# Routing 18 full expert tiles before the last attention batch ends, in a fused token, attention and expert kernel

### Which function is being tuned?

```python
h = concatenate([tok_ref(x, W, b, cls_token, pos_emb), txt], axis=1)       # 4 x 549 x 256
h = h + attn_ref(layernorm(h), w_q, w_k, w_v, w_o)                         # 16 heads of 64, causal
h = h + ffn_ref(layernorm(h), router, gating, up, down)

def ffn_ref(x, router_DE, gating_EDF, up_EDF, down_EFD):                   # D=256, E=8, F=512
    probs = softmax(x @ router_DE)
    weights, indices = top_k(probs, 2)
    norm_weights = softmax(weights)
    full_weights_BTE = sum(one_hot(indices) * norm_weights[..., None], axis=2)
    fuse = silu(x @ gating_EDF) * (x @ up_EDF)                             # per expert
    return einsum('BTED,BTE->BTD', fuse @ down_EFD, full_weights_BTE)
```

### What does the change do?

The tokens of the first three batches (15 of the 20 token groups) are routed in steps of VectorE between the head pairs of the fourth batch. Of each expert's tokens there only whole tiles of 128 are taken, 18 tiles in all (PRE); their map is made by 30 products among the O products of the last batch. The row number is given to the map as two small parts and the weight as two float32r parts, so that the map's products are float32r with four planes and not float32 with two. The other 24 tiles (POST) hold what is left and the fourth batch; they are routed by VectorE in steps behind each of the first expert tiles, with a map of 40 products behind tiles 11 and 13, and run through the experts from the last to the first, so that experts 3 to 0 are loaded a second time. The first 18 tiles add into two result planes without waiting for one another (a row's second choice goes into the second plane); then one DMA adds the second plane to the first, and the other 24 tiles add one after the other as before. The weights of experts 0 to 2 are loaded in the first block, where the ring now shares its memory with tensors of attention. At the start of the kernel the half-shifted copy of the image patches is read from DRAM directly and no longer copied from the first one, and some loads and the second patch product come in another order.

```diff
-NTILE = (2 * NTOK + E * (SLOT - 1)) // SLOT
+NPRE = (B - 1) * NT
+PRE = -(-(2 * (B - 1) * T - E * (SLOT - 1)) // SLOT)
+POST = (2 * NTOK - PRE * SLOT + E * (SLOT - 1)) // SLOT
+NTILE = PRE + POST
+FAR = 64.0 * SLOT
+MERGED = -(-(B - 1) * T // 16) * 16
...
+    def top(self, to):
+        v = self.nc.vector
+        self.link(v.tensor_reduce(self.r[:, to, :], self.pr, AX.X, ALU.max))
+        self.link(v.tensor_tensor(self.eq, self.pr, self.spread(self.r[:, to, :]), ALU.is_equal))
+
+    def pick(self, k):
+        v = self.nc.vector
+        self.link(v.tensor_tensor(self.eq, self.eq, self.ahead.unsqueeze(1).to_broadcast([128, self.n, E]), ALU.mult))
+        self.link(v.tensor_reduce(self.r[:, 7, :], self.eq, AX.X, ALU.max))
+        self.link(v.tensor_tensor(self.one_hot[:, k, :, :], self.eq, self.spread(self.r[:, 7, :]), ALU.is_equal))
...
+        if p == 4 and last:
+            units += [("C", 0)]
...
-    units += [("O", i) for i in range(NT)]
+    units += [("O", i) for i in range(2)] + ([("M", 0)] if last else []) + [("O", i) for i in range(2, NT)]
...
+        def gather(pool, t):
+
+            pool.indirect_dma_start(
+                out=xg[:, t % NG, :], out_offset=None, in_=x2rows[0:SPARE + (B - 1) * T if t < PRE else ROWS, :],
+                in_offset=bass.IndirectOffsetOnAxis(ap=row[:, t:t + 1].bitcast(U32), axis=0)
+            ).then_inc(xg_in[t % NG], 16)
...
                             for ch in range(CH):
-                                sp.dma_start(
-                                    px[ch * P:(ch + 1) * P, g, 64 * side + 1:64 * side + T0, :].rearrange(
-                                        "y (r q) d -> y r (q d)", r=G),
-                                    x[2 * g + side, ch].rearrange("(r y) w -> y r w", y=P)).then_inc(px_in[g], 16)
-
-                    def shift_images(g):
-
-                        sp.wait_ge(px_in[g], 16 * 2 * CH)
-                        flat = px[:, g, :, :].rearrange("k s d -> k (s d)")
-                        sp.dma_start(flat[KP:2 * KP, 0:COLS * P - DX], flat[0:KP, DX:COLS * P]).then_inc(px_shifted[g], 16)
+                                rows = x[2 * g + side, ch].rearrange("(r y) w -> y r w", y=P)
+                                for half in range(2):
+                                    at = half * KP + ch * P
+                                    into = px[g][at:at + P, 64 * side + 1:64 * side + T0, :].rearrange("y (r q) d -> y r (q d)", r=G)
+                                    sp.dma_start(into[:, :, 0:IMG - half * DX],
+                                                 rows[:, :, half * DX:IMG]).then_inc(px_in[g], 16)
...
+                    sp.wait_ge(unit_ready, frames[B].is_ready(("K", NPAIR - 1)))
+                    load_expert(sp, ring, 0)
+                    sp.wait_ge(we_in, 32)
+                    sp.sem_inc(we_ready, 1)
+                    load_expert(sp, ring, 1)
+                    sp.wait_ge(we_in, 64)
+                    sp.sem_inc(we_ready, 1)
+                    sp.wait_ge(unit_ready, frames[B].is_ready(("M", 0)))
+                    sp.wait_ge(y_ready, B * NPAIR)
+                    load_expert(sp, ring, 2)
+                    store_batch(B - 1, True)
...
+                    def loads():
+
+                        pool.wait_ge(tile_hot_made, 1)
+                        pool.wait_ge(weigh_made, 1)
+                        for h in range(2):
+                            pool.wait_ge(turn_ready[h], (B * NPAIR - 1) * NTURN)
+                        for k in range(2):
+                            for a, of in enumerate(((id_hi, id_two)[k], id_lo, pieces[:, 0, k, :], pieces[:, 1, k, :])):
+                                nc.gpsimd.tensor_tensor(load_a[:, k, :, a, :], tile_hot_a[:, k, :, :],
+                                                        of[:, 0:NPRE].unsqueeze(2).to_broadcast([128, NPRE, PRE]),
+                                                        ALU.mult).then_inc(load_made, 1)
...
+                            loads()
                             rstd_of(norm_no(b, 1, last), 0, NT - 1)
                             rstd_of(norm_no(b, 1, last), NT - 1, NT)
+                            pool.wait_ge(x2_out, 32 * (B - 1))
+                            for k in range(2):
+                                pool.wait_ge(es_out[k], 16 * PIECES)
+                            pool.wait_ge(row_made, 1)
+                            pool.wait_ge(plane_out, 32)
+                            for t in range(NHEAD):
+                                gather(nc.gpsimd, t)
...
+                    def count_pre(fr):
+                        u = ("C", 0)
+                        claim(fr, u)
+                        pe.wait_ge(consts, 2)
+                        pe.wait_ge(chosen_made, 1)
+                        flat = chosen_a.rearrange("p k e -> p (k e)")
+                        n = NPRE * E
+                        nc.tensor.matmul(work[:, fr.banks[u][0], 0:n], tri, flat, start=True, stop=True)
+                        nc.tensor.matmul(work[:, fr.banks[u][0], n:2 * n], ones, flat, start=True, stop=True
+                                         ).then_inc(unit_ready, 1)
+
+                    def map_pre(fr):
+                        pe.wait_ge(hot_made, 8)
+                        pe.wait_ge(load_made, 8)
+                        pe.wait_ge(y_done, 1 + B * NPAIR)
+                        for k in range(2):
+                            for n in range(NPRE):
+                                mm = nc.tensor.matmul(y_text[:, 0:4 * PRE], lane_of_place(k, n),
+                                                      load_a[:, k, n, :, :].rearrange("p a t -> p (a t)"),
+                                                      start=(k + n == 0), stop=(k * n == NPRE - 1))
+                        mm.then_inc(unit_ready, 1)
...
+                    def pre_step(fr, p):
+
+                        if p == 0:
+                            for k in range(2):
+                                dve.wait_ge(es_out[k], 16 * PIECES)
+                            dve.wait_ge(xhat_free, B)
+                            dve.wait_ge(unit_free, fr.is_free(("L", B - 2)))
+                            pre.shift().then_inc(exp_asked, 1)
+                        elif p == 1:
+                            dve.wait_ge(consts, NCONST)
+                            dve.wait_ge(valid_made, 2)
+                            dve.wait_ge(exp_given, 1)
+                            pre.scale()
+                            pre.top(1)
+                            pre.pick(0)
+                            pre.drop()
+                        elif p == 2:
+                            pre.top(4)
+                            pre.pick(1)
+                            pre.differ().then_inc(pair_asked, 1)
+                            pre.choose().then_inc(chosen_made, 1)
+                            split_ids()
...
+                            link(nc.vector.tensor_tensor(sums_a, full_a.unsqueeze(1).to_broadcast([128, E, E]), lower_e, ALU.mult))
+                            link(nc.vector.tensor_reduce(span_a[:, 0, :], sums_a, AX.X, ALU.add))
+                            link(nc.vector.tensor_tensor(span_a[:, 1, :], span_a[:, 0, :], full_a, ALU.add))
+                            link(nc.vector.tensor_scalar(span_a, span_a, float(PRE), None, ALU.min))
+                            link(nc.vector.tensor_tensor(taken, span_a[:, 1, :], span_a[:, 0, :], ALU.subtract))
...
+                            nc.vector.tensor_tensor(tile_hot_a, slot_f[:, 0, :, :].unsqueeze(3).to_broadcast([128, 2, NPRE, PRE]),
+                                                    tiles[:, 0:PRE].unsqueeze(1).unsqueeze(1).to_broadcast([128, 2, NPRE, PRE]),
+                                                    ALU.is_equal).then_inc(tile_hot_made, 1)
...
+                    def pre_lanes(k):
+
+                        if k == 0:
+                            dve.wait_ge(unit_ready, frames[B].is_ready(("K", NPAIR - 1)))
+                        for kk, lo, hi, one_, two_ in LANES:
+                            if kk == k:
+                                for a, z, t in ((lo, lo + 4, one_), (lo + 4, hi, two_)):
+                                    nc.vector.tensor_tensor(t[:, 0:z - a, :], slot_f[:, 1, k, a:z].unsqueeze(2).to_broadcast([128, z - a, SLOT]),
+                                                            lanes.unsqueeze(1).to_broadcast([128, z - a, SLOT]), ALU.is_equal
+                                                            ).then_inc(hot_made, 1)
...
+                    def pre_rows(fr):
+
+                        dve.wait_ge(unit_ready, fr.is_ready(("M", 0)))
+                        link(nc.vector.tensor_copy(map_a, y_text[:, 0:4 * PRE].rearrange("p (a t) -> p a t", a=4)))
+                        dve.sem_inc(unit_free, 1)
+                        nc.vector.tensor_tensor(share2[:, 0:PRE], map_a[:, 2, :], map_a[:, 3, :], ALU.add)
```

(197 more changed lines are left out.)

550 lines of the change are left out of this document (330 added, 220 removed).

### What does the profiler show before the change?

The page is one execution under the profiler, slowest core; times in us unless marked ns, Lnnn a source line. Parts: engine busy times, 40 slices in busy tenths (PEclk is TensorE's granted clock), DMA queues, the critical chain, the costliest instruction groups (busy, mean ns, idle before and its releaser), DMA issues. The chain is left out here.

```text
span 903.1 us, 18204 instructions
## 1 busy us (share of the span) xinstructions
PE 812.8 (90%) x6272; PEld 657.9 (73%) x6272; DVE 534.8 (59%) x1564; ACT 409.3 (45%) x1156; POOL 375.9 (42%) x460
## 2 busy tenths in 40 slices
PE   4899999999999999999999999883579999999992
PEld 3667777887777797777787777672568877788882
DVE  1677777666777665777675676645814444344441
ACT  1357767516777714777641766620013322222320
POOL 1046566304665503576420534501524444455542
PEclk8899999999999999999999999995559999999997
DMA  9503333112343203334201000005754566633334
GB/s 225 175 16 126 130 106 118 60 62 94 118 132 110 100 1 132 106 110 137 84 35 51 2 1 2 2 1 190 279 174 94 152 167 184 187 60 59 60 42 117
DMA packets 57327, 90.34 MB, mean 100 GB/s; under 512 B 5974, under 2 KB 27080, under 8 KB 57192
## 3 DMA queue, kind: packets, MB, share of 16 engines
q1 hardware_dynamic: 49176, 78.16, 26.1%
q0 software_dynamic: 8064, 11.02, 7.3%
HBM read 53.11 MB, written 37.68 MB: 101 GB/s over the span
## 5 line engine op out<-in xcount | busy, mean ns | idle before, releaser
L415 POOL TENSOR_TENSOR prob<-prob,share 128x549 f32<-128x549 f32 (+4 forms) x288 | 187.1, 684 | 178.4 <-DVE share L959 178.4
L746 ACT ACTIVATE prob<-prob,low 128x549 f32<-128x549 f32 (+4 forms) x320 | 168.8, 530 | 101.9 <-DVE low L953 101.9
L953 DVE CUSTOM_DVE_ANT_0 prob<-work,mask 128x552 f32<-128x552 f32 (+4 forms) x320 | 134.4, 458 | 42.0 <-PE work L551 41.8
L1272 POOL DMA_INDIRECT ysum<-yb,row x42 | 66.5, 1584 | 109.8 <-DMA ysum<-yb,row 77.8
L611 PE MATMUL y_text<-shared,v_mem 128*64 128x512 f32 (+4 forms) x640 | 101.0, 427 | 1.0 <-DVE shared L984 0.9
L423 POOL TENSOR_TENSOR shared<-shared,es_hi 128x512 fp32r<-128x512 f32 x48 | 52.3, 1111 | 80.8 <-ACT es_hi L777 80.8
L488 PE MATMUL work<-xhi,weights_a 128*128 128x276 f32 x256 | 78.4, 306 | 7.0 <-DVE low L953 6.4
L727 ACT ACTIVATE qk_hi<-work 128x552 fp32r<-128x552 f32 x64 | 40.4, 632 | 86.2 <-PE work L490 86.2
L582 PE MATMUL turned<-ident,prob 128*128 128x128 f32 x448 | 72.2, 292 | 5.8 <-POOL prob L415 5.8
L490 PE MATMUL work<-xhi,weights_b 128*128 128x276 f32 x256 | 75.0, 293 | 0.0
L489 PE MATMUL work<-xlo,weights_a 128*128 128x276 f32 x256 | 74.9, 293 | 0.0
(11 more groups left out here) (203 smaller groups left out, 2022.9 us busy)
## 6 DMA issues: line engine op xcount, KB each, us to landing
ring<-wsplit SPq DMA_DIRECT2D x16, 1536.0 KB, 9.9
wsplit<-es_hi SPq DMA_DIRECT2D x48, 256.0 KB, 2.7
wsplit<-shared SPq DMA_DIRECT2D x48, 256.0 KB, 3.2
shared<-_L_ffn_kernel_gating_EDF SPq DMA_DIRECT2D x16, 256.0 KB, 2.7
shared<-in_L_ffn_kernel_up_EDF SPq DMA_DIRECT2D x16, 256.0 KB, 2.8
shared<-in_L_ffn_kernel_down_EFD SPq DMA_DIRECT2D x16, 256.0 KB, 2.9
out<-ysum SPq DMA_DIRECT2D x1, 2196.0 KB, 8.9
acc<-in_txt SPq DMA_DIRECT2D x4, 512.0 KB, 9.1
```

The lines of the kernel that those rows point to most:

```text
L415: nc.gpsimd.tensor_tensor(rows, rows, share[0:SIZE[i], p % 2, i, h:h + 1].to_broadcast([SIZE[i], SEEN[i]]), ALU.mult).then_inc(norm_done, 1)
L746: nc.scalar.activation(rows, rows, ACT.Exp, scale=-1.0, bias=low[0:SIZE[i], p % 2, i, h:h + 1], accum_out=total[0:SIZE[i], p % 2, i, h:h + ...
L953: nc.vector.tensor_tensor_reduce(dst, src, m, 1.0, 3.0e38, ALU.add, ALU.min, low[rows, p % 2, i, h:h + 1]).then_inc(unit_free, 1)
```

### How long did it take before?

| | before |
|---|---|
| time, median of 3 | 907.31 us (905.71 to 908.28) |
| profiled execution, time and span | 904.82 us, span 903.1 us |
| TensorE products (PE) busy | 812.8 us, 90% |
| VectorE (DVE) busy | 534.8 us, 59% |
| ScalarE (ACT) busy | 409.3 us, 45% |
| GpSimd (POOL) busy | 375.9 us, 42% |
| mean granted TensorE clock | 0.937 of full speed |
| HBM read, written | 53.11 MB, 37.68 MB |

### What did the forecast say?

TensorE was taken to bound the kernel on both sides of one routing hole; 907.3 us less 43 and 1.5, plus 7.6, 4, 3, 2 and 1, gave 880.4, said as 879 us, 8 times in 10 between 866 and 892.

### What happened to the run time?

Faster: a run takes 1.6% less time than it did.

The changed kernel takes 890.52 us (median of 4 runs, 888.09 to 891.98), the kernel before 906.51 us in all its runs by then (904.61 to 908.28): ratio 0.984, 95% interval 0.9806 to 0.9873. It is faster by 1.6% (14.5 us of 907.31) by this ratio, and by 16.0 us between the two medians, where 28 us were forecast. The profiled executions differ by 13.2 us in span.

The account below looks back on a forecast made before the run.

Parts of the forecast that it names:

- The hole: Between attention and expert tiles, 621.22 to 665.58 us: TensorE's 44.4 us there nearly all leave the path, 43 us off.
- The merge and the four weight loads: On GpSimd and DMA beside the expert tiles: chained additions had waited without stopping TensorE, so only 1 us more.
- The sum: Whole kernel: 907.3 - 43 + 7.6 + 4 + 3 + 2 + 1 - 1.5 = 880.4 us, said as 879.
- The way named by which the time could end above the kernel before: Held-back additions and VectorE's steps stop TensorE, 20 us more each: about 919 us; slower by over 0.3%: 0.04.
- The routing steps in attention: VectorE's routing work in the attention block, in lumps of some 4 us, can hold TensorE up: 4 us added.
- The map among the output products and the row arithmetic: Behind the second output product: map products 3.2 us; table writes and row arithmetic delay the last norm 2 us.
- The routing in the first 18 tiles: In the expert tiles: VectorE's routing steps can hold TensorE up, 3 us added, beside 4.4 us of map products.
- The start: At the kernel's start the 4.7 us wait for shifted patches goes, but other loads bound it: 1.5 us off.

### Why was the prediction wrong?

The direction was right and the size was not: 879 us was forecast and 890.5 measured. That lies at the upper end of the range of 866 to 892 (by the ratio of 0.984 it is 892.8 us, just above), and the gain is 14.5 to 16 us where 28 were expected. Point by point:

- **The hole** between attention and the expert tiles, of which 43 us were to go. It went: TensorE had stood from 621.2 to 665.6 us but for the map's products, and in the changed kernel the second block starts at 633.9 us and turns its first tile 0.3 us later. This step held.
- **The merge and the four weight loads, priced at 1 us together, is the step that failed.** They cost 21.9 us against a kernel without either: leaving out the merge alone gave 878.6 us, the four loads alone 876.6, both 868.6. The reasoning was that the additions before had waited 77.8 us for one another without stopping TensorE. The total says nothing of the room left, and the second half was not so: in the kernel before TensorE had already stopped four times for gathered rows among its tiles, 3.9 us in sum. A step of the chain of additions takes 4.6 us (3.9 to land and 0.7 until the next starts) and a tile on TensorE 4.87, so a chain that has fallen behind catches up only 0.3 us a tile. The merge stopped it for 11.3 us, and the loads stretched single additions from 3.9 to 7.5 to 8.7 us. GpSimd issues a tile's gather behind an earlier tile's addition, so gathers went out late, and beside the merge and the loads they also landed late: the four for which TensorE stopped, 8.1 us in sum, took 10.3, 6.2, 6.9 and 7.3 us where the median is 3.6. No run separates the late issue from the slow landing.

  About half of the cost is not waiting: TensorE's products took 811.0 us where they took 800.8 without merge and loads, at the lower clock behind each stop. All this makes the last 24 tiles 17.7 us longer than in the kernel before, 136.4 us for 118.7, and is the main reason why the gain is some 15 us and not 28 or more.
- The kernel before lost time in the same way, with four loads during its tiles. Without merge and reloads the last 24 tiles take 113.9 us, 4.8 us less than in the kernel before. The sum left this out.
- The way named by which the time could end above the kernel before was the same mechanism, with 20 us for merge and loads and 20 more for VectorE's steps. The first 20 came nearly in full, 21.9 against a kernel without them; of the second there were 7.
- On the DMA side the Trainium skill, page "DMA: Bandwidth & Descriptors", section "Queues, rings and completion order", says that each DMA engine goes round among the queues that it has work for, packet by packet. The trace is in line with that: additions that land in 3.9 us alone took 7.5 to 8.7 us while a load held all the engines busy. In which order the packets went no run here shows.
- **The routing steps in attention, priced at 4 us, cost 7.2 us.** From pair to pair the steps of 2.2 and 2.3 us of VectorE cost 0.5 and 0.6 us, those of 2.8 us 1.0, and the one of 3.6 us 3.1. With 17.1 us of like operations added to the steps the fourth batch's first output product came 28 us later. VectorE's free 6 us in 20 were spread over its waits, and its masked scores are what TensorE waits for next.
- The idle time in the pairs also cost clock: 0.91 from 520 to 540 us where the kernel before had 1.00. The Trainium skill, page "TensorE: Matmul & The Clock Gate", section "Part 1: The HAM clock gate", says that activity releases the throttle and that it is on by default. By that rule idle time costs more than its own length; the trace agrees, in that 17.1 us of added operations made the batch 28 us longer at a clock of 0.83 to 0.90, and the same 6266 products took 823.3 us in that kernel for 811.0, so that 11 to 12 of the 28 us are the clock's.
- **The map among the output products and the row arithmetic, priced at 3.2 and 2 us, cost 4.9 us:** the third output addition came 7.7 us after the second where it had been 2.8. The 30 products took 3.4 us; most of the rest is the next output products, 0.214 us each at a granted clock of 0.50 where they take 0.117 at full clock, and not the row arithmetic.
- **The routing in the first 18 tiles, priced at 3 us beside 4.4 of map products, was about right.** From the first to the 18th weighted tile go 88.5 us, where 17 steps of 4.87 are 82.8: 5.7 us. But the kernel before lost 6.4 us there, to additions stretched by its own loads, so that next to it nothing was lost.
- **The start, priced at 1.5 us off, gave 1.7 us,** for TensorE then waited 5.2 us for the patch weights.
- Not foreseen: the border of the two blocks. From the start of the last logits to the start of the second block it was 6.5 us and is 8.5; stores and gathers are then under way. No run tells which of them holds it.

Up to the first turned tile: 44.4 us of hole off and 0.3 left, 1.7 off at the start, and 7.2 (pairs), 4.9 (map), 2.0 (border) and 0.3 (elsewhere) back: 31.4 us. From there to the 42nd weighted tile 16.6 us were given back and behind it 1.6, which leaves the 13.2 us of the two spans.

### What carries over to other kernels?

Waits in a side chain that seem to stop nobody are no measure of room: compare the step of a serial chain with the step of what it runs beside, and ask how a delay put into it is ever worked off. When a stage's serial routing is moved under a busy stage, price the DMA work and the barriers that the split adds, and try the kernel without each. Free time of an engine in sum does not price a step put between its other work: here steps of up to 2.3 us cost 0.6 us at most and one of 3.6 us cost 3.1. Where TensorE is made to stop, count the slower products behind the stop as well: here they were about half of the loss.

### What did the runs show of the hardware?

- Additions by indirect DMA (128 rows of 1 KB) landed in 3.6 to 3.9 us alone and in 7.5 to 8.7 us beside a load of 3 MB, and gathers took 6.2 to 7.3 us beside one and 10.3 us beside the merge (the median from issue to landing is 3.6 us over the tiles).
- One accumulating DMA from DRAM to DRAM of 1,648 KB took 11.3 us.
- Operations of VectorE on 120 elements that are linked by a semaphore follow one another each 0.316 us, with 0.285 us for one.
- 17.1 us of such operations between the head pairs made the batch 28 us longer, at a granted clock of 0.83 to 0.90.
- After a stop of 3.9 us TensorE's granted clock was 0.50 from 754 to 760 us, and a product took 0.214 us for 0.117 at full clock.
